# A causal attention stage: the masks leave TensorE, the sums run two blocks behind, and the eight PSUM banks are split anew

**Trace summary.** One profiled execution on the slowest core, in us unless ns is written; L12 is line 12 of the kernel. 1 busy time (PEld: TensorE's weight loads), 2 busy tenths in 40 slices (PEclk: granted clock), 3 DMA queues, 4 the chain that ended last, 5 costly groups with the idle time before them and its releaser, 6 DMA issues. The chain is left out here.

```text
span 1367.6 us, 21613 instructions
## 1 busy us (share of the span) xinstructions
PE 1256.6 (92%) x6712; PEld 885.1 (65%) x6713; DVE 571.1 (42%) x1026; ACT 555.7 (41%) x1002; POOL 366.2 (27%) x379
## 2 busy tenths in 40 slices
PE   4799999999999998997997886899998999999995
PEld 3575445445454453885786665788877888778884
DVE  3336666676776763443551134422232222322221
ACT  4363665665765665332321134322242222322221
POOL 7221131221221301011044642223322232223321
PEclk9655999999999999996999898999999999999998
DMA  4920111211211100422266365633235333433332
GB/s 146 50 62 20 44 46 26 55 32 32 54 40 33 47 17 2 177 108 78 46 88 94 43 131 139 216 62 61 54 54 138 61 57 55 134 61 61 55 56 36
DMA packets 66469, 94.81 MB, mean 69 GB/s; under 512 B 25366, under 2 KB 25622, under 8 KB 66276
## 3 DMA queue, kind: packets, MB, share of 16 engines
q1 hardware_dynamic: 47652, 56.59, 16.3%
q0 software_dynamic: 16448, 33.18, 14.9%
q10 hardware_dynamic: 2304, 4.20, 1.3%
HBM read 49.62 MB, written 27.37 MB: 56 GB/s over the span
## 5 line engine op out<-in xcount | busy, mean ns | idle before, releaser
L777 ACT ACTIVATE b_e<-b_sc_t 128x512 f32<-128x512 f32 (+3 forms) x384 | 179.7, 485 | 147.7 <-PE b_sc_t L708 99.7
L812 DVE TENSOR_REDUCE b_mx<-b_ring 128x1 f32<-128x512 f32 (+3 forms) x384 | 195.7, 546 | 94.8 <-PE b_ring L681 46.9
L45 PE MATMUL e_ps_y<-W,e_hh 128*128 (+1 forms) x560 | 185.3, 413 | 19.2 <-DVE e_hl L1611 15.1
L45 PE MATMUL e_ps_g<-W,e_xh 128*128 (+1 forms) x560 | 186.6, 415 | 14.2 <-DVE W L876 10.7
L45 PE MATMUL e_ps_u<-W,e_xh 128*128 (+1 forms) x560 | 172.4, 389 | 0.0
L705 PE MATMUL b_sc_t<-W 97*128 97x512 f32 (+3 forms) x384 | 153.9, 424 | 2.2 <-issue 2.2
L705 PEld LDWEIGHTS b_sc_t<-W 97*128 97x128 f32 x384 | 73.0, 194 | 125.3 <-ACT b_e L777 98.0
L1420 POOL DMA_INDIRECT v<-xn,e_pairs x54 | 62.9, 1166 | 317.6 <-issue 227.2
L681 PE MATMUL b_ring<-W 96*128 96x512 f32 (+3 forms) x384 | 141.9, 415 | 1.2 <-issue 0.9
L1606 DVE TENSOR_TENSOR v<-e_ps_u,v 128x512 f32<-128x512 f32 x70 | 48.3, 690 | 226.3 <-PE e_ps_u L45 226.1
L1611 DVE TENSOR_TENSOR e_hl<-e_ps_h,e_hh 128x512 fp32r<-128x512 f32 x70 | 48.4, 691 | 221.5 <-ACT e_hh L1574 221.5
(11 more groups left out here) (204 smaller groups left out, 1888.5 us busy)
## 6 DMA issues: line engine op xcount, KB each, us to landing
stage<-in_w SPq DMA_DIRECT2D x14, 1024.0 KB, 10.5
W<-W SPq DMA_DIRECT2D x128, 64.0 KB, 2.0
W<-b_lo SPq DMA_DIRECT2D x128, 64.0 KB, 2.0
stage<-in_wg SPq DMA_DIRECT2D x7, 1024.0 KB, 10.1
out<-c_h SPq DMA_DIRECT2D x16, 256.0 KB, 2.1
xn<-c_xn SPq DMA_DIRECT2D x16, 256.0 KB, 2.0
v<-xn ACTq DMA_DIRECT2D x16, 256.0 KB, 5.3
out<-v POOLq DMA_DIRECT2D x16, 256.0 KB, 7.0
```

The costliest lines, as they stand in the source:

```text
L45: last = pe.matmul(out, l, r, start=(i == 0), stop=(i == len(terms) - 1))
L777: act.activation(e[:, j % (2 * HPG), 0:w], sc_t[j % ST][:, 0:w], ACT.Exp, scale=SCALE).then_inc(ex, 1)
L812: dve.tensor_reduce(out, ring_bank((kind, n, what))[:, 0:width(what)], AXX, ALU.max).then_inc(mx_ok, 1)
```

**Timings so far.**

- time, median of 3 runs: 1379.92 us (1377.68 to 1387.07)
- the profiled execution's own time: 1369.3 us
- its span: 1367.6 us
- mean granted TensorE clock: 0.938
- busy over the span: TensorE matmuls, VectorE, ScalarE, GpSimd: 1256.6, 571.1, 555.7, 366.2 us
- units of attention in the steady state: about 135 to 510 us of the span
- busy in 310 to 360 us of the span: TensorE, VectorE, ScalarE, GpSimd: 49.61, 33.26, 31.05, 11.53 us of 50
- granted clock in the same 50 us: 1.00

**Computes.**

```python
q, k = _rope(q), _rope(k)
attn = jnp.einsum('bihk,bjhk->bijh', q, k) * scale
causal = jnp.triu(jnp.ones((S, S), dtype=bool), 1)
attn = jnp.where(causal[None, :, :, None], MASK_FILL, attn)
attn = jax.nn.softmax(attn, axis=2)
out = jnp.einsum('bijh,bjhk->bihk', attn, v)
```

**Modification.**

- The mask matmuls go, with `identb` and `mask_k`. Row maxima of tiles on the diagonal are taken by a VectorE `tensor_tensor_reduce` that adds the mask from SBUF and takes the maximum. In the transposed direction the exponentials are taken unmasked, and GpSimd zeroes those above the diagonal with an `affine_select`, one for the 4 heads of each diagonal block.
- The exponentials have three buffers of a block instead of two; the third lies where `out_w` lay. `weigh` and `sum` come two blocks behind.
- `out_w` is loaded in the last unit of attention instead of at the end of `phase_a`.
- Three banks hold transposed scores and three form the ring.

```diff
-        ST, RING = 2, 4
+        ST, RING = 3, 3
-        e = sb("e", [P, 2 * HPG, QB], F32)
+        pair = sb("e", [P, 2, HPG, QB], F32)
+        e = [pair[:, 0, :, :], pair[:, 1, :, :], keep["e_room"]]
...
-                behind = (n, i - 1) if i > 0 else (n - 1, NB - 1)
+                behind = (n, i - 2) if i > 1 else (n - 1, NB + i - 2)
...
-                    if h == 1:
+                    if h == 0:
                         out.append(("weigh", *behind))
-                    elif h == HPG - 1:
+                    elif h == 2:
                         out.append(("sum", *behind))
...
-                    if parts and (h % 2 == 0 or behind[0] == n):
+                    if parts:
                         out.append(parts.pop(0))
...
+                    elif kind == "out_load":
+                        sp.wait_ge(lo_ok, UNITS * PROJ)
+                        sp.wait_ge(top_ok, UNITS * PROJ * HPG)
+                        sp.dma_start(keep["out_w"], t["out_w"].rearrange("(c p) n -> p c n", p=P)
+                                     ).then_inc(keep["out_w_in"], 16)
...
+                    elif kind == "score_t" and what % HPG == HPG - 1 and diagonal(what // HPG):
+                        i = what // HPG
+                        pool.wait_ge(ex, n * NH + (i + 1) * HPG + ST)
+                        own = e[i % 3][:, :, 0:P]
+                        pool.affine_select(out=own, in_=own, compare_op=ALU.is_ge, fill=0.0, base=0,
+                                           pattern=[[0, HPG], [1, P]], channel_multiplier=-1).then_inc(masked, 1)
...
-                    mm = pe.matmul(out[:, 0:w], q3t[0:KS, b, Q, h, at:at + P], k3t[0:KS, b, h, s:s + w],
-                                   start=True, stop=not diag)
-                    if diag:
-                        mm = pe.matmul(out[:, w - P:w], identb[:, :], keep["mask_q"][:, :], start=False, stop=True)
+                    pe.matmul(out[:, 0:w], q3t[0:KS, b, Q, h, at:at + P], k3t[0:KS, b, h, s:s + w],
+                              start=True, stop=True).then_inc(smax, 1)
...
-                    if diag:
-                        mm = pe.matmul(sc_t[j % ST][:, 0:P], identb[:, :], keep["mask_k"][:, :], start=False, stop=True)
...
-                        pe.wait_ge(ex, n * NH + (i + 1) * HPG + ST)
+                        if diagonal(i):
+                            pe.wait_ge(masked, masked_of(n, i))
+                        else:
+                            pe.wait_ge(ex, n * NH + (i + 1) * HPG + ST)
...
-                        dve.tensor_reduce(out, ring_bank((kind, n, what))[:, 0:width(what)], AXX, ALU.max
-                                          ).then_inc(mx_ok, 1)
+                        w = width(what)
+                        scores = ring_bank((kind, n, what))[:, 0:w]
+                        if s + w < (qt + 1) * P:
+                            dve.tensor_reduce(out, scores, AXX, ALU.max).then_inc(mx_ok, 1)
+                        else:
+                            dve.tensor_tensor_reduce(out=scores, in0=scores,
+                                                     in1=keep["mask_q"][:, QB - w:QB], scale=1.0, scalar=LOWEST,
+                                                     op0=ALU.add, op1=ALU.max, accum_out=out).then_inc(mx_ok, 1)
```

More of the change, by code:

```diff
@@ L34 @@
 NEG = -1.0e30
+LOWEST = -3.0e38
 HF = DK // 2
@@ L139, in _ @@
                 const["clear"](sp)
-                sp.dma_start(keep["out_w"], t["out_w"].rearrange("(c p) n -> p c n", p=P)
-                             ).then_inc(keep["out_w_in"], 16)
                 const["end"](sp)
-                sp.wait_ge(keep["out_w_in"], 16)
             @block.gpsimd
@@ L244, in bias @@
                         pe.matmul(pw[j][0:EMBX, :], only[:, :], brl[:, w], start=False, stop=True).then_inc(fold, 1)
-                pe.wait_ge(const["made"], 2)
+                pe.wait_ge(const["made"], 1)
                 turn("w", 0)
@@ L398, in phase_b @@
 def phase_b(nc, t, keep):
-    vo, ident, identb, cs = keep["q"], keep["ident"], keep["identb"], keep["cs"]
+    vo, ident, cs = keep["q"], keep["ident"], keep["cs"]
     rs, wq, wr, q3t, k3t = keep["rs"], keep["wq"], keep["wr"], keep["q3t"], keep["k3t"]
@@ L438, in phase_b @@
         st = sem("st")
+        masked = sem("masked")
         ex = sem("ex")
@@ L470, in ends, with diagonal, masked_of @@
             return i == NB - 1 or blocks[i + 1][1] == 0
+        def diagonal(i):
+            Q, kt = blocks[i]
+            return kt * P >= Q * QB
+        def masked_of(n, i):
+            return n * sum(map(diagonal, range(NB))) + sum(map(diagonal, range(i + 1)))
         def offset(i):
@@ L487, in beside @@
             if n + 1 == UNITS:
-                return sorted(out + [(0.1 + 0.2 * c, ("out_w", n, c)) for c in range(DC)], key=lambda step: step[0])
+                return sorted(out + [(0.0, ("out_load", n, 0))]
+                              + [(0.3 + 0.15 * c, ("out_w", n, c)) for c in range(DC)], key=lambda step: step[0])
             for p, (start, split) in enumerate(((0.0, 0.1), (0.12, 0.22), (0.35, 0.45), (0.55, 0.65))):
@@ L534, in attend @@
             if n + 1 == UNITS:
-                out += [("weigh", n, NB - 1), ("sum", n, NB - 1)] + [("norm", n, (0, r)) for r in range(RECS)]
+                for i in range(NB - 2, NB):
+                    out += [("weigh", n, i), ("sum", n, i)]
+                out += [("norm", n, (0, r)) for r in range(RECS)]
             return out
@@ L679, in score @@
                     w, at = width(piece), qt * P - Q * QB
-                    diag = s + w == (qt + 1) * P
-                    mm = pe.matmul(out[:, 0:w], q3t[0:KS, b, Q, h, at:at + P], k3t[0:KS, b, h, s:s + w],
-                                   start=True, stop=not diag)
-                    if diag:
-                        mm = pe.matmul(out[:, w - P:w], identb[:, :], keep["mask_q"][:, :], start=False, stop=True)
-                    mm.then_inc(smax, 1)
+                    pe.matmul(out[:, 0:w], q3t[0:KS, b, Q, h, at:at + P], k3t[0:KS, b, h, s:s + w],
+                              start=True, stop=True).then_inc(smax, 1)
                 def maxima(n, Q):
@@ L703, in score_t @@
                     pe.wait_ge(ex, n * NH + j + 1)
-                    diag = kt * P >= Q * QB
-                    mm = pe.matmul(sc_t[j % ST][:, 0:QB - off], k3t[0:KS + 1, b, h, kt * P:(kt + 1) * P],
-                                   q3t[0:KS + 1, b, Q, h, off:QB], start=True, stop=not diag)
-                    if diag:
-                        mm = pe.matmul(sc_t[j % ST][:, 0:P], identb[:, :], keep["mask_k"][:, :], start=False, stop=True)
-                    mm.then_inc(st, 1)
+                    pe.matmul(sc_t[j % ST][:, 0:QB - off], k3t[0:KS + 1, b, h, kt * P:(kt + 1) * P],
+                              q3t[0:KS + 1, b, Q, h, off:QB], start=True, stop=True).then_inc(st, 1)
                 def weigh(n, b, g, i, which):
@@ L723, in weigh @@
                         mm = pe.matmul(acc[which][h * DK:(h + 1) * DK, off:QB], lhs,
-                                       e[:, (HPG * i + h) % (2 * HPG), 0:QB - off], start=(kt == 0), stop=ends)
+                                       e[i % 3][:, h, 0:QB - off], start=(kt == 0), stop=ends)
                     if which == 1:
@@ L775, in step @@
                         if j % HPG == 0:
-                            act.wait_ge(pv, n * NB + NB + j // HPG - 1)
-                        act.activation(e[:, j % (2 * HPG), 0:w], sc_t[j % ST][:, 0:w], ACT.Exp, scale=SCALE
+                            act.wait_ge(pv, n * NB + NB + j // HPG - 2)
+                        act.activation(e[j // HPG % 3][:, j % HPG, 0:w], sc_t[j % ST][:, 0:w], ACT.Exp, scale=SCALE
                                        ).then_inc(ex, 1)
@@ L1620, in setup @@
 def setup(nc, ctx, t, keep):
-    ident, identb, cs = keep["ident"], keep["identb"], keep["cs"]
+    ident, cs = keep["ident"], keep["cs"]
     zeros = ctx.enter_context(nc.sbuf_tensor("zeros", [P, D], F32))
@@ L1647, in make @@
         pool.wait_ge(zero, 1)
[L1648 to L1652, removed]
+        pool.affine_select(out=ident[:, :], in_=zeros[:, 0:P], compare_op=ALU.not_equal, fill=1.0, base=0,
                            pattern=[[-1, P]], channel_multiplier=1).then_inc(made, 1)
-        pool.affine_select(out=keep["mask_k"][:, :], in_=zeros[:, 0:P], compare_op=ALU.is_ge, fill=NEG, base=0,
-                           pattern=[[1, P]], channel_multiplier=-1).then_inc(made, 1)
+        pool.affine_select(out=keep["mask_q"][:, :], in_=zeros[:, 0:QB], compare_op=ALU.is_ge, fill=NEG,
+                           base=QB - P, pattern=[[-1, QB]], channel_multiplier=1).then_inc(made, 1)
         pool.iota(none[:, :, 0:1], pattern=[[0, SLOTS]], base=TOKENS, channel_multiplier=1).then_inc(none_ok, 1)
         pool.memset(none[:, :, 1:2], 0).then_inc(none_ok, 1)
-        pool.wait_ge(made, 4)
+        pool.wait_ge(made, 2)
         pool.wait_ge(none_ok, 2)
@@ L1675, in build @@
         keep = {
```

(7 more changed lines are left out.)

**Effect.** Run time went down by 2.4%.

| | before | after |
|---|---|---|
| time, median | 1379.76 us (4 runs) | 1348.31 us (4 runs, 1347.45 to 1350.13) |
| ratio to before | | 0.9761, 95% interval 0.9728 to 0.9794 |
| profiled execution: its time, its span | 1369.3, 1367.6 us | 1347.45, 1345.8 us |
| matmul instructions in the profile | 6712 | 6200 |

A forecast was written before the change was run, and what follows sets the result against it. TensorE was taken to bound steady attention, busy 49.61 of 50 us. From 1380 us, minus 41 for masks, minus 5 for the third bank, plus 15 for VectorE, gave about 1349 us, range 1328 to 1374.

The forecast's parts named there:

- The price of a mask: TensorE in steady attention: 512 mask matmuls go, 0.08 us each, 41 us saved, bounds 20 and 113 us.
- The order, counted as free: Attention: sums come two blocks later, so GpSimd's 64 selects hide in its idle time; no time term.
- 5 us credited: Transposed scores in attention: a third bank loosens weight loads' wait for ScalarE, mostly hidden already, so 5 us saved.
- 15 charged: Attention: VectorE gets fuller and TensorE waits for it with three ring banks instead of four, 15 us lost.
- The dearer maximum: VectorE's masked row maximum reads a second input, 684 ns against 675; perhaps 10 us more work with the accumulation.
- VectorE at 77% of the stage: Steady attention: VectorE's load rises from 67% to about 77%, fullest in the second half of a unit.
- A select: GpSimd in attention: 64 selects at about 1.3 us each, hidden in its idle time.
- The rival: GpSimd queues behind a normalisation, TensorE waits some 6 us per unit, 1395 us; slower by over 1% had chance 0.09.

**Why the prediction was right, and where its steps were not.**

The main cause of the 31.4 us is the 512 mask matmuls that left TensorE, the engine that bounds attention. With everything else of the change kept and only these put back, the kernel took 1380.5 us beside 1373.8 for the kernel before, a ratio of 1.0049; the changed kernel is at 0.9761. That is 40 us, or 77 ns for each mask, of which the rest of the change gives some back.

**The price of a mask.** The prediction took 0.08 us from start-to-start times where the listed length was 0.23 us, and so 41 us. With the order of the changed kernel it measured 77 ns at three and three banks (40 us) and, from the ratios 1.0040 and 0.9709, 89 ns at two and four (45 us). With the order of before it was 54 ns (28 us). In the kernel before, a second mask behind the first cost 47 ns. So 0.08 us is the right size for the orders that were built, and not a constant of the matmul. The Trainium skill, page "TensorE: Matmul & The Clock Gate", section "Back-to-back issue gap", gives about 56 ns from one matmul of 128 columns to the next at full clock, and about 81 ns in a stream where each has a weight load. The trace agrees with the first at the doubled masks (0.06 us from start to start); the 77 to 89 ns lie about the second, though they are what a removed matmul gave and not a spacing.

**The order, counted as free.** The prediction gave the sums two blocks behind no term of their own; they were only to hide the selects. They do two things. With the masks off TensorE they are worth 12 us (1346.0 without them, 1334.1 with them, at two and four banks). Without them, from 135 to 480 us, weight loads waited 15.6 us for GpSimd and matmuls stood idle for it for 8.9 us, and in the profiled execution the clock fell to half behind such a wait. With the masks on, the order cost 6.2 us (1378.1 beside 1371.9, two and four banks). So masks and order do not add up: off alone -28, order alone +6, both -40 us (1334.1 beside 1373.8).

**The split of the banks and VectorE: 5 us credited, 15 charged.** The prediction credited the third bank for transposed scores with 5 us, as ScalarE would be waited for less, and charged 15 us for VectorE: some dearer work, and TensorE waiting for it because the ring has three banks instead of four. With eight banks the two come together, and their net was forecast as +10 us. With two banks for transposed scores and four in the ring the changed kernel took 0.9709 of before instead of 0.9761, so the split cost some 7 us. The sign of the net was right and its size near. The traces have both parts. With two and four, the matmuls were idle for ScalarE for 5.0 us (135 to 480 us), with three and three not at all, which fits the credit. Against it, weight loads waited 18.0 us for VectorE with the ring of three and 2.2 with four, and the matmuls' wait for ScalarE's copy of the accumulator, which the prediction did not name, was 7.3 us instead of 1.5. How the 7 us divide among these three was not tried, and idle matmuls show only 0.5 of the 1.2 us by which a unit differs, so this part of the cause stays open.

**VectorE's work.** The dearer maximum was put at about 10 us of work and VectorE at 77% of the stage. Its busy time in attention rose by 13.4 us (283.05 to 296.44), and in the steady state it was busy for 38.8 of 50 us, so both were forecast well. The work itself hardly reached the end: with the plain maximum everywhere a unit was 0.25 us shorter in the trace, 2 us in all, and the waits for VectorE were still 17.0 us. By the times that kernel took 0.9724 (0.9677 to 0.9771) of before, which does not tell it from the changed kernel's 0.9761.

**GpSimd.** A select was put at 1.3 us and takes 0.64. The rival, in which GpSimd comes late behind a normalisation and TensorE waits 6 us in each unit, did not happen: in all of attention one weight load of the changed kernel waited for a select, for 0.6 us, and no matmul did.

So the mechanism was right in the main, and that 1349 us met the measured 1348.3 so closely is partly luck, because smaller misses cancel. From the runs the sum reads: order +6, masks -45, banks +7, together -32 us. The forecast had order 0, masks -41, third bank and VectorE together +10, in all -31. The order that was left out made it 6 us too good, and the other two terms 7 us too bad.

**What to carry to other kernels.**

Price a small matmul by the starts of its neighbours, with and without it, and not by its listed length: 0.23 us was listed here, and 0.05 to 0.09 us was what taking it away gave. When work leaves the engine that bounds, the engine that takes it over becomes a new step between producer and consumer, so give that step slack in the same change: the slack was worth 12 us here with the move, and cost 6 us without it. The total of the weight loads' waits does not say which ring needs a buffer: here they waited 112 us for ScalarE instead of 88 in the faster kernel, nearly all of it behind running matmuls. A buffer taken from another ring has to be counted there, and building both splits settles it.

**What the hardware showed that was not expected.**

- A mask of 128 columns delays its successors as well: two ring matmuls behind one took 0.64 us instead of 0.56, and 0.55 instead of 0.47 where a transposed score followed. A second mask right behind the first, the same matmul again, added 0.05 us and no further delay.
- The combined add and maximum on VectorE is two instructions: the pass (701 ns for 512 columns, beside 683 for a plain maximum) and a read of the accumulator of 140 ns, 256 times. By their lengths the reads would be 36 us, but the engine's busy time in attention rose by only 13.4 us, since a read runs beside the next operation. The Trainium skill, page "VectorE: DVE Perf Modes", section "Two Vector instructions with no wait between them", says that an operation which also writes out its accumulator is two instructions; the trace agrees.
- With the masks off, sums only one block behind and two and four banks, TensorE was busy for 4.45 and then 3.73 of 5 us, and the granted clock then fell from full (2.4 GHz) to half (1.2 GHz) for about 17 us. The unit in which this fell took 56.6 us, its neighbours 49.4. The same wait of 1.27 us stood in six other units, and it was followed by a fall only in the last of them. With sums two blocks behind and two and four banks, the clock fell for a few microseconds in two units of the steady state, which took 1.0 us longer than the others.
- The unchanged experts took 734 to 744 us in eight profiled executions, so in single profiles gains of a few microseconds elsewhere are read better from the stretch that was changed than from the span.
